# Layer 0's block sums over two streams of items, layer 1's source terms out of the gather ring by a transfer

**Profiler page.** The page is one execution under the profiler, slowest core; times in us unless marked ns, Lnnn a source line. Parts: engine busy times, 40 slices in busy tenths (PEclk is TensorE's granted clock), DMA queues, the critical chain, the costliest instruction groups (busy, mean ns, idle before and its releaser), DMA issues. The chain is left out here.

```text
span 7860.3 us, 107019 instructions
## 1 busy us (share of the span) xinstructions
PE 6163.6 (78%) x27711; PEld 4538.5 (58%) x27712; DVE 3532.0 (45%) x8542; ACT 2062.7 (26%) x4647; POOL 3813.2 (49%) x4022
## 2 busy tenths in 40 slices
PE   3798887787876699956588888887199998898299
PEld 3555555555554577733366666666176777676187
DVE  4211113333332444423355555555666666677810
ACT  1123440000010244411022222222112345576121
POOL 0567777777777211157777777777110000000421
PEclk9898888888897799978789899998599999999599
DMA  6777668999996111167767777776288888665610
GB/s 198 250 242 230 227 226 314 339 347 346 337 348 214 46 47 66 55 175 238 233 225 244 239 239 234 245 237 221 63 262 258 257 256 249 209 206 177 207 51 17
DMA packets 602077, 1685.18 MB, mean 214 GB/s; under 512 B 114392, under 2 KB 344349, under 8 KB 512210
## 3 DMA queue, kind: packets, MB, share of 16 engines
q1 hardware_dynamic: 330047, 955.30, 35.9%
q0 software_dynamic: 190336, 655.07, 26.2%
q10 hardware_dynamic: 81463, 72.34, 2.9%
HBM read 1073.83 MB, written 613.29 MB: 215 GB/s over the span
## 5 line engine op out<-in xcount | busy, mean ns | idle before, releaser
L728 POOL DMA_INDIRECT rows_ring<-h_rows,src_idx x1660 | 1726.9, 1040 | 652.0 <-issue 505.2
L2004 POOL DMA_INDIRECT x_sb<-xn_rows,src_tile x1563 | 1532.7, 981 | 471.2 <-issue 449.8
L821 PE MATMUL agg_ps_sum<-agg_rows,agg_sel_w 128*128 128x257 f32 x3080 | 991.5, 470 | 277.1 <-DMA agg_rows<-edge_rows 209.9
L2778 PE MATMUL sums_ps_sum<-x_sb,sums_weighted 128*125 x4124 | 965.7, 387 | 134.6 <-DVE sums_weighted L2742 104.8
L2778 PEld LDWEIGHTS sums_ps_sum<-x_sb,sums_weighted 128*125 128x125 f32 x4124 | 753.2, 188 | 346.9 <-issue 232.1
L2742 DVE SCALAR_TENSOR_TENSOR sums_weighted<-x_sb 128x125 f32 x2062 | 720.0, 349 | 372.5 <-PE sums_ps_sum L2778 270.3
L821 PEld LDWEIGHTS agg_ps_sum<-agg_rows,agg_sel_w 128*128 128x128 f32 x3080 | 530.5, 216 | 516.9 <-issue 376.9
L797 DVE TENSOR_TENSOR agg_sel<-iota,dst_item 128x1280 bf16<-128x1280 f32 x166 | 250.3, 1508 | 878.0 <-PE agg_ps_sum L822 875.4
L2708 POOL DMA_INDIRECT node_tops<-tops,last_edge x98 | 94.5, 964 | 964.1 <-DMA x_sb<-row_lots 963.7
L2305 PE MATMUL mix_ps_f<-mix_w,mix_ht 128*128 128x256 f32 x1600 | 391.9, 400 | 0.9 <-ACT mix_ht L2343 0.9
L2296 PE MATMUL mix_ps_h<-mix_x1t,mix_w 128*128 128x256 f32 x1600 | 384.6, 396 | 0.7 <-ACT mix_x1t L2358 0.7
(11 more groups left out here) (620 smaller groups left out, 10597.2 us busy)
## 6 DMA issues: line engine op xcount, KB each, us to landing
row_lots<-x_sb SPq DMA_DIRECT2D x195, 1048.0 KB, 5.3
x_sb<-row_lots SPq DMA_DIRECT2D x195, 1048.0 KB
edge_rows<-rows_ring POOLq DMA_DIRECT2D x154, 1290.0 KB
agg_rows<-edge_rows SPq DMA_DIRECT2D x154, 1290.0 KB, 8.0
fin_z<-sums SPq DMA_DIRECT2D x97, 642.5 KB, 3.7
sums<-sums_z ACTq DMA_DIRECT2D x500, 112.4 KB, 5.7
rows_ring<-h_rows,src_idx POOLq DMA_INDIRECT x1660
ctx_xt<-xn_turned SPq DMA_DIRECT2D x100, 256.0 KB, 3.4
```

The costliest lines, as they stand in the source:

```text
L728: pool.indirect_dma_start(self.ring[:, s, i, :], None, self.table, bass.IndirectOffsetOnAxis(g.src_idx[:, item:item + 1], 0)).then_inc(sel ...
L821: pe.matmul(ps[:, bass.ds(off, W)], sel_w[:, u, j, :], tiles[:, j, 0:W], start=False, stop=False, skip_group_check=True)
L2004: pool.indirect_dma_start(self.ring[:, s, i, :], None, g.xn_rows, bass.IndirectOffsetOnAxis(g.src_tile[:, tile:tile + 1], 0)).then_inc(sel ...
L2778: pe.matmul(ps[0:M, bass.ds(bank, SW)], weighted[:, s + j, :, :].rearrange("p n w -> p (n w)"), rows[:, bass.ds(off, SW)], start=False, st ...
```

**Starting point.**

| what | us |
|---|---|
| time, median of 3 runs (lowest to highest) | 7878.77 (7864.41 to 7997.01) |
| time of the profiled execution | 7862.15 |
| span of the profile | 7860.3 |
| busy: TensorE, GpSimd, VectorE, ScalarE | 6163.6, 3813.2, 3532.0, 2062.7 |
| block-sum stage: first load of rows to last matmul on them | 1209.1 to 2625.7 |
| in it, last gather starts | 2614.8 |
| layer 1's gathers: first to last start (1,563) | 3423.8 to 5481.2 |
| single words of the MLP stage: first issued, last landed | 3394.8 to 3421.8 |

**Task.**

```python
def _L0_gnn_ref(x, weight, bias, edge_src, edge_dst, edge_weight):
    xw = jnp.matmul(x, weight)
    msgs = xw[edge_src] * edge_weight[:, None]
    z = jax.ops.segment_sum(msgs, edge_dst, num_segments=N_NODES)
    return z + bias

def _L1_gnn_ref(x, edge_index, edge_weight, ...):
    ...
    e = jax.nn.leaky_relu(al_src[src] + al_dst[dst], NEG_SLOPE)
    emax = jax.ops.segment_max(e, dst, num_segments=n)
    ee = jnp.exp(e - emax[dst])
    att = ee / jax.ops.segment_sum(ee, dst, num_segments=n)[dst]
    gat = jax.ops.segment_sum(att[..., None] * hg[src], dst, num_segments=n)
    ...

xn = _layernorm(x, axis=-1)
x = x + _L0_gnn_ref(xn, L0_gnn_weight, L0_gnn_bias, src, dst, edge_weight) + _L0_mix_ref(xn[None], ...)[0]
x = x + _L0_ffn_ref(_layernorm(x, axis=-1)[None], ...)[0]
xn = _layernorm(x, axis=-1)
x = x + _L1_gnn_ref(xn, edge_index, edge_weight, ...) + _L1_mix_ref(xn[None], ...)[0]
x = x + _L1_ffn_ref(_layernorm(x, axis=-1)[None], ...)[0]
```

**Change tried.** STORED_LOTS falls from 154 to 70, the number gathered before the block-sum stage. That stage takes the 166 lots in a new order: 96 lots straight from the ring and 70 from DRAM, alternately (direct, stored, ... seven to a period). Each stream has two PSUM banks. VectorE works out, in `item_tables`, the order in which the blocks of the two streams end (98 blocks and one block that both streams share), as a table of events; ScalarE follows it, and VectorE adds the two parts of the shared block. TensorE's, VectorE's and SyncE's loops over lots are written out. In layer 1 SyncE issues a second transfer for each lot, five words of each row from the ring to the table, in place of GpSimd's copy. The transfers of single words at the end of the MLP stage are issued earlier in it. The rows of padding are written by one transfer for each array instead of ten.

```diff
@@ -49,8 +49,12 @@
 LOT_ROWS = 10
 LOTS = ITEMS // LOT_ROWS
 LOT_RING = 3
-STORED_LOTS = 154
-assert (LOTS - STORED_LOTS) % (2 * LOT_RING) == 0 and STORED_LOTS % 2 == 0
+STORED_LOTS = 70
+DIRECT_LOTS = LOTS - STORED_LOTS
+SPLIT = STORED_LOTS * LOT_ROWS
+EVENTS = NODE_BLOCKS + 1
+SUM_BANK = 512
+ROUND = 12582912.0
...
                                   what[full:EDGES].rearrange("(t p) -> t p", t=1)).then_inc(copied, 16)
                 act.wait_ge(pads_set, 4)
                 for to, pad in ((g.dstP, pad_dst), (g.wP, pad_w)):
-                    for t in range(EDGE_TILES, ALL_TILES):
-                        act.dma_start(to[t:t + 1, :], pad[:, :]).then_inc(copied, 16)
+                    act.dma_start(to[EDGE_TILES:ALL_TILES, :], pad[:, :]).then_inc(copied, 16)
                 for to, pad in ((g.srcP, pad_src), (g.dstP, pad_dst), (g.wP, pad_w)):
-                    act.dma_start(to[EDGE_TILES - 1:EDGE_TILES, EDGE_TAIL:P], pad[:, EDGE_TAIL:P]).then_inc(copied, 16)
-                for i, pad in enumerate((pad_src[:, EDGE_TAIL:P], pad_dst[:, EDGE_TAIL:P], pad_w[:, EDGE_TAIL:P].bitcast(I32))):
+                    act.dma_start(to[EDGE_TILES - 1:EDGE_TILES, EDGE_TAIL:P], pad[0:1, EDGE_TAIL:P]).then_inc(copied, 16)
+                for i, pad in enumerate((pad_src[:, EDGE_TAIL:P], pad_dst[0:1, EDGE_TAIL:P], pad_w[0:1, EDGE_TAIL:P].bitcast(I32))):
                     act.dma_start(g.edge_words[EDGE_TILES - 1:EDGE_TILES, i * P + EDGE_TAIL:(i + 1) * P], pad).then_inc(copied, 16)
 
-                n = 18 + 2 * (ALL_TILES - EDGE_TILES)
+                n = 20
                 flat = g.dst_terms.rearrange("(p a) c -> p (a c)", p=P)
                 width = flat.shape[1]
...
@@ item_tables, VectorE @@
+                def order():
+                    N = NODE_BLOCKS
+                    block = g.iota[:, 0:EVENTS]
+                    own, late, in_b, end, lot, part, at, rank, need, first, bank, word, clamped, out, seed, diag, hot, sink = (
+                        row[name] for name in ("own", "late", "in_b", "end", "lot", "part", "at", "rank", "need", "first", "bank", "word",
+                                               "clamped", "out", "seed", "diag", "hot", "sink"))
+                    ends = starts[:, 1:N + 1]
...
+                    whole(lot, end, -1.0 - (LOT_ROWS - 1) / 2, LOT_ROWS)
+                    whole(part, lot, -1.0, 3)
...
+                    for i, of in enumerate((clamped, out, seed, bank)):
+                        done(dve.scalar_tensor_tensor(sink[:, :], of[:, :], 1.0, g.ident[:, 0:EVENTS], ALU.mult, ALU.mult, accum_out=vals[:, i:i + 1]))
+                    dve.sem_inc(ranked, 1)
+                    done(dve.tensor_scalar(first[:, :], own[:, :], 1.0, None, ALU.is_le))
...
+                    dve.wait_ge(listed, 1)
+
+                    done(dve.memset(need[:, 0:2], 0.0))
...
+                    for k in range(ITEM_GROUPS):
+                        done(dve.scalar_tensor_tensor(sink[:, :], block, in_block[:, k:k + 1], word[:, :], ALU.is_equal, ALU.mult,
+                                                      accum_out=code[:, k:k + 1]))
+                    dve.tensor_copy(ctl[:, :], code[:, :]).then_inc(code_ready, 1)
...
-                dve.tensor_copy(g.blk_end[:, :], starts[0:1, 1:NODE_BLOCKS + 1])
-                dve.tensor_scalar(ctl[:, :], block_of[:, :], 1.0, None, ALU.add).then_inc(code_ready, 1)
+                order()
...
+                pe.wait_ge(ranked, 1)
+                pe.matmul(ps[:, 0:EVENTS], g.ones[0:EVENTS, :], row["diag"][0:EVENTS, :], start=True, stop=True)
+                for i in range(4):
+                    mm = pe.matmul(ps[0:1, (i + 1) * EVENTS:(i + 2) * EVENTS], vals[0:EVENTS, i:i + 1], row["hot"][0:EVENTS, :], start=True, stop=True)
+                mm.then_inc(listed, 1)
...
+def sum_order():
+
+    lots = []
+    for k in range(DIRECT_LOTS // 4):
+        for j in range(4):
+            lots.append((True, 4 * k + j))
+            if j < 3 and 3 * k + j < STORED_LOTS:
+                lots.append((False, 3 * k + j))
+    return lots
...
-                edges.run(pool, g, begin, STORED_LOTS)
-                for lot in range(STORED_LOTS, LOTS):
-                    if lot < STORED_LOTS + LOT_RING:
+                for m in range(DIRECT_LOTS):
+                    lot = STORED_LOTS + m
+                    if m < LOT_RING:
                         pool.wait_ge(edges.stored[lot % LOT_RING], 16 * (lot // LOT_RING))
                     else:
-                        pool.wait_ge(item_used, (lot - LOT_RING + 1) * LOT_ROWS)
+                        pool.wait_ge(item_used, used_to[(True, m - LOT_RING)])
                     edges.fetch(pool, g, lot)
...
@@ aggregate0, SyncE @@
+                whole = 3 * (STORED_LOTS // 3)
+                periods = whole // 3
+                words = ctl[:, 0:7 * periods * LOT_ROWS].rearrange("a (k s r) -> a k s r", s=7, r=LOT_ROWS)
+                in_direct = g.ctl_row[SPLIT:SPLIT + 4 * periods * LOT_ROWS].rearrange("(a k s r) -> a k s r", a=1, s=4, r=LOT_ROWS)
+                in_stored = g.ctl_row[0:whole * LOT_ROWS].rearrange("(a k s r) -> a k s r", a=1, s=3, r=LOT_ROWS)
+                for i in range(4):
+                    sp.dma_start(words[:, :, 2 * i, :], in_direct[:, :, i, :]).then_inc(ctl_loaded, 16)
+                for i in range(3):
+                    sp.dma_start(words[:, :, 2 * i + 1, :], in_stored[:, :, i, :]).then_inc(ctl_loaded, 16)
+                for n in range(7 * periods, LOTS):
+                    direct, lot = order[n]
+                    item = (STORED_LOTS + lot if direct else lot) * LOT_ROWS
+                    sp.dma_start(ctl[:, n * LOT_ROWS:(n + 1) * LOT_ROWS],
+                                 g.ctl_row[item:item + LOT_ROWS].rearrange("(a r) -> a r", a=1)).then_inc(ctl_loaded, 16)
+                for lot in range(STORED_LOTS):
+                    sp.wait_ge(edges.stored[lot % LOT_RING], 16 * (lot // LOT_RING) + 16)
+                    if lot >= 2:
+                        sp.wait_ge(item_used, used_to[(False, lot - 2)])
+                    sp.dma_start(rows[:, lot % 2, :, :].rearrange("p i c -> p (i c)"), g.edge_rows[lot, :, :]).then_inc(loaded[lot % 2], 16)
...
@@ aggregate0, VectorE @@
+                for n, (direct, lot) in enumerate(order):
+                    u = n % 2
+                    at = (STORED_LOTS + lot if direct else lot) * LOT_ROWS
+                    if n >= 2:
...
+                b = dve.value_load(g.split[0:1, 0:1], min_val=0, max_val=NODE_BLOCKS - 1)
+                dve.wait_ge(kept, EVENTS)
+                dve.tensor_tensor(x_block(g, b), x_block(g, b), g.x_sb[:, NODE_BLOCKS, :], ALU.add).then_inc(joined, 1)
+                dve.tensor_tensor(g.deg_cnt[:, bass.ds(b, 1), :].rearrange("p o c -> p (o c)"),
+                                  g.deg_cnt[:, bass.ds(b, 1), :].rearrange("p o c -> p (o c)"), g.deg_cnt[:, NODE_BLOCKS, :], ALU.add)
+                dve.wait_ge(joined, 1)
+                dve.memset(g.x_sb[:, NODE_BLOCKS, :], 0.0)
...
@@ aggregate0, TensorE @@
-                def load_blocks(lot):
+                def load_words(n):
                     _, v = nc.values_load_multi_w_load_instructions(
-                        ctl[0:1, bass.ds(lot * LOT_ROWS, 2 * LOT_ROWS)], [mybir.EngineType.PE], min_val=0, max_val=127,
-                        skip_runtime_bounds_check_because="item_tables writes one more than a block's number")
+                        ctl[0:1, n * LOT_ROWS:(n + 2) * LOT_ROWS], [mybir.EngineType.PE], min_val=0, max_val=2047,
+                        skip_runtime_bounds_check_because="item_tables writes a count up to 103 and one of four banks")
                     return v[0:LOT_ROWS], v[LOT_ROWS:2 * LOT_ROWS]
 
-                def multiply(v, lot, u, tiles):
-                    pe.wait_ge(sel_ready, lot + 1)
+                def multiply(v, n, u, tiles):
+                    pe.wait_ge(sel_ready, n + 1)
                     for j in range(LOT_ROWS):
                         need = v[j] & 127
-                        off = nc.s_assert_within(need % 2 * BANK, 0, BANK, skip_runtime_bounds_check_because="a bank of two")
+                        off = nc.s_assert_within(v[j] & 3 * BANK, 0, 3 * BANK, skip_runtime_bounds_check_because="a bank of four")
                         pe.wait_ge(free, need)
                         pe.matmul(ps[:, bass.ds(off, W)], sel_w[:, u, j, :], tiles[:, j, 0:W], start=False, stop=False, skip_group_check=True)
                         pe.matmul(ps[:, bass.ds(off + W, 1)], sel[:, u, j, :], g.ones_bf[:, 0:1],
                                   start=False, stop=False, skip_group_check=True).then_inc(item_used, 1)
 
-                def body(k, first):
-                    v = load_blocks(2 * k)
-                    for u in range(2):
-                        pe.wait_ge(loaded[u], 16 * k + 16)
-                        multiply(v[u], 2 * k + u, u, rows[:, u, :, :])
-
-                def direct(k, first):
```

(128 more changed lines are left out.)

99 lines of the change are left out of this document (73 added, 26 removed).

**Outcome.** New time over old: 0.9848, so faster.

The median fell from 7878.77 us (3 runs, 7864.41 to 7997.01) to 7764.37 us (3 runs, 7764.12 to 7769.94). The ratio is 0.9848, with a 95% interval of 0.9808 to 0.9888. The profiled execution took 7769.94 us, its span 7768.1 us.

What follows compares the result with a forecast made beforehand. GpSimd was taken to bound the block sums and pace layer 1. Savings of 80 (block sums), 18 (copies), 20 (single words) and 5 us (pads), less 3 (VectorE chain), sum to 120 us: 7,759 us, range 7,680 to 7,870.

Steps and rivals of the forecast that it cites:

- GpSimd sets the pace of the block sums: Block-sum stage: GpSimd is the bound, issuing gathers without a pause while TensorE, busy for 80%, waits for rows.
- The forecast of 0.59 us for each, 50 us in all: Block-sum stage: 84 stores dropped from GpSimd, each about 0.59 us beyond the usual pause, 50 us in all.
- the 80 us forecast for this stage: Block-sum stage: 960 gathers at 1.25 + 0.13 us make 1,325 us against 1,405, 80 us less.
- The relief of the DMA queues: Block-sum stage: 84 stores and 84 loads of 1.3 MB leave the queues, freeing nothing while GpSimd is the bound.
- The cost of meeting VectorE: Block-sum stage: contention with VectorE costs gathers about 0.8 us per ten-item lot and stays, as VectorE's operation count stays.
- TensorE stays hidden: Block-sum stage: TensorE needs some 6.4 us a lot, 45 us for seven, against 55 us for four gathered lots.
- Layer 1's copies, 18 us: Layer 1, where GpSimd sets the pace: 196 copies leave it, each costing 0.39 us less 0.30, 18 us less.
- The single words, 20 us: End of MLP stage: three single-word transfers, about 25 us with little beside them, move under other work, 20 us less.
- The start: Merged pad rows give some 5 us; VectorE's longer chain for the order of events takes back about 3.
- The way to slower: Layer 1's second transfer: 1,024 20-byte pieces a lot, 36 ns each, 2.3 us per queue; at twice that, about 8,090 us.

**Why the prediction was right.**

The main cause of the gain is that GpSimd, which sets the pace of layer 0's block sums, has 84 stores less to issue there. They took it 50 us; with 84 short stores put back the stretch from the first gather to the last matmul of the block sums was 53 us longer. That is two thirds of the 76 us by which the change shortened this stretch, from 2379.1 to 2303.5 us.

The forecast was 7,759 us and the median is 7764.37. Agreement to 5 us is in part luck. The trace of the changed kernel is 92 us shorter than that of the kernel before, not 120. The stages that the change touches gave 109 us together, and the sums over sets of edges, which it does not touch, took 16 us back. The median of the kernel before, 7878.77 us, lay 14 to 19 us below its medians beside the later runs. What counts is whether the terms hold.

- **GpSimd sets the pace of the block sums: shown.** In the stage it issues 960 gathers, each 1.08 us and a pause of 0.30 us, and TensorE waits 299 us for them. The 84 stores that left its program took 0.585 us each. The forecast of 0.59 us for each, 50 us in all, is right. With 84 stores of a tenth of the bytes put back the kernel took 7829.38 us.
- **Of the 80 us forecast for this stage, 30 had no reason.** The forecast set 960 gathers at 1.38 us, 1,325 us, against 1,405 now, while it also said that what a gather loses to VectorE stays. In the kernel before a gather with its pause took 1.42 us, so the stores alone make 50 us of the 80. The other 30 came from rounded prices: 1.25 us for an undisturbed gather with its pause and 0.13 for VectorE, where the trace of before has 1.26 and 0.16. The 1,405 us, besides, end where the last gather starts. In the changed kernel the gathers with their pauses take 1,337 us, 12 more than forecast. It was luck that they did get shorter, from a mean of 1,107 to 1,077 ns, 29 us in 960.
- **Why the mean gather fell: by where the gathers start, not by the queues.** A gather that starts outside VectorE's two selection operations took 949 ns on average before and 948 after. What changed is the others: 357 of the 960 started inside one of the two and took 1,376 ns on average, now 333 do and take 1,318. This repeats: 1,102 to 1,108 ns in three traces with the old order of the lots, 1,059 to 1,077 in five with the new one and 1,084 with the short stores put back. Which part of the new order shifts the starts was not tried.
- **The relief of the DMA queues frees nothing: shown.** The forecast held the gathers' excess for contention with VectorE and not for crowded queues. 168 MB copied besides in the stage brought the share of the DMA engines back from 0.53 to 0.86 (from about 165 to 302 GB/s); the mean gather was 1,059 ns and the kernel took 7758.86 us.
- **The cost of meeting VectorE is there still: shown.** The forecast took 0.13 us a gather for it. The mean gather is 1,077 ns in the changed kernel and 946 ns when both selection operations (the comparison that makes the one-hot matrix and the product with the weights) read one of their inputs from PSUM: 0.131 us. That kernel took 7650.64 us. The Trainium skill, in "SBUF — State Buffer", section "SBUF: two separate sides", says that a VectorE operation with two SBUF inputs holds the port pair it shares with GpSimd for the whole instruction, against a GpSimd operation that reads SBUF. The traces agree for GpSimd: gathers that start inside such an operation took 2.02 and 2.25 us, one inside an operation with one PSUM input 0.95. That a gather counts as an operation that reads SBUF is an inference (its indices lie there). VectorE's own operations take the same 1.49 us with and without the PSUM input.
- **TensorE stays hidden: shown.** The forecast gave it 45 us for seven lots against 55 us for the four that GpSimd gathers meanwhile. From 1400 to 2400 us it is busy for 78%. Its waits for rows are 299 us, and still 221 us in the kernel with PSUM inputs, where the stretch is 119 us shorter.
- **Layer 1's copies, 18 us: shown.** Its gathers went from 2057.4 to 2038.6 us, and to 2060.8 with the copies put back on GpSimd.
- **The single words, 20 us: shown.** The forecast was that their transfers at the end of the MLP stage would go under other work. The stage went from 795.7 to 776.0 us, and to 795.6 with them put back at its end.
- **The start was mis-sized.** The forecast gave 5 us to the merged rows of padding and took back 3 for VectorE's longer chain that works out the order of the events, a net gain of 2 us; it was a loss of 5. The kernel before with merged pads reached the same point at 111.4 us in place of 110.9, so merging gave nothing; with the longer chain it is 115.7.
- **The way to slower was priced from the wrong rows.** The forecast feared 36 ns on a queue for each 20-byte piece of layer 1's new transfer, from single words written to DRAM. The records of the packets give 8.9 ns on average for the 60,416 such pieces in 600 us of layer 1, and the share rose from 0.72 to 0.80. The danger was four times smaller than stated. With that transfer made three times, layer 1's gathers took 46 us more, while GpSimd waited 58 us for the added transfers to land; the queues were not full (share 0.86).

**What to carry to other kernels.**

Where GpSimd issues gathers back to back and sets the end, count its instructions and not the bytes: a direct store cost it the same 0.59 us for 132 KB and for 1.3 MB, so keep data in the ring and let the idle engines work from there. Then look at what VectorE runs beside the gathers: here an operation that reads two SBUF tensors stretched the gathers that start inside it, and one input in PSUM took that away without making the operation slower. Move both of two such operations that run back to back: one alone brought about 20 ns a gather of the 131. Which engine is the next bound decides what it brings: up to the block sums the same edit gave 119 us with the new order of the lots and 48 us in the old one, where GpSimd then waited 98 us for TensorE.

**What was not expected of the hardware.**

Either one of two back-to-back operations that reads two SBUF tensors costs the gathers nearly as much as both: 1,057 and 1,059 ns with one left, 1,077 with two, 946 with none. And the lengthening hits only a gather that starts inside the operation: of the 960 in the changed kernel, 146 were under way when one began and took 948 ns, like those that met none. The same lengthening can be read in layer 1, where gathers take 1.05 to 1.15 us in a row of additions and products of two SBUF tensors and 0.95 to 0.96 outside of it (changed kernel, timeline of both engines):

```profile
4514.31 0.96 POOL L2118 DMA_INDIRECT x_sb<-xn_rows,src_tile  x1 [0.30 <-issue]
...
4516.56 0.69 DVE L2547 TENSOR_TENSOR mix_r<-mix_r,mix_ln 128x512 f32<-128x512 f32 x1
4516.93 1.15 POOL L2118 DMA_INDIRECT x_sb<-xn_rows,src_tile  x1 [0.30 <-issue]
4517.29 0.69 DVE L2550 TENSOR_TENSOR mix_xx<-mix_xx,mix_r 128x512 f32<-128x512 f32 x1
...
4523.80 0.95 POOL L2118 DMA_INDIRECT x_sb<-xn_rows,src_tile  x1 [0.30 <-issue]
```

The mean of the 1,563 gathers there is 981 ns, the median 957 and the least 951. An estimate of what is left to gain in layer 1 is 1,563 x 0.024 to 0.030 us, 38 to 47 us; that was not tried, and that VectorE's operations cause all of it is not shown.
